# Order of the first step of a unit: TensorE's last sums ahead of the norm's statistics, and ScalarE's copy of u ahead of a decay

### What does this kernel compute?

```python
def mamba_block(x, ...):                       # x = rmsnorm(h, norm_w[l])
    xi, z = split(x @ in_proj.T)
    xi = silu(causal_conv4(xi) + cb)
    dt, Bm, Cm = split(xi @ x_proj.T)
    dt = softplus(dt @ dt_proj.T + dt_b)
    dA = exp(dt[..., None] * A)                # the decay
    dBu = dt[..., None] * Bm * xi[..., None]   # u = dt * xi
    # over time: h = dA * h + dBu;  y = sum over states of h * C
    y = (y + xi * D) * silu(z)                 # the gate
    return y @ out_proj.T                      # added to h
```

### What was edited?

On TensorE, step 0 of a unit has its work in another order. Before: `ss` chunk 0, the sum of tile 0 of the old unit's last step, `ss` chunk 1, the sum of tile 1. After: both sums, then both chunks. All other steps keep their order. On ScalarE, in steps 15 and 31, `copy_u` stands ahead of the first of the step's two decays, where it stood behind it. No instruction and no wait is added or removed.

```diff
 # TensorE, unit()
-                for e in range(GT):
-                    if e < len(todo):
-                        chunk(i, p, todo[e], before)
-                        before = (i, todo[e])
-                    if s or not early(i, 1):
+                if s == 0:
+                    for e in range(GT):
+                        if not early(i, 1):
+                            state_sum(*old, e)
+                    for m in todo:
+                        chunk(i, p, m, before)
+                        before = (i, m)
+                else:
+                    for e in range(GT):
+                        if e < len(todo):
+                            chunk(i, p, todo[e], before)
+                            before = (i, todo[e])
                         state_sum(*old, e)
 # ScalarE, unit()
-                if go:
-                    decay(*nxt, 0)
                 if s == NS - 1:
                     copy_u(i, 1)
                 elif s == STEPS - 1 and ahead:
                     copy_u(i + 1, 0)
+                if go:
+                    decay(*nxt, 0)
                 for m in todo[:1]:
                     take_chunk(i, p, m)
```

### Where does the old version spend its time?

The page is one execution under the profiler, slowest core; times in us unless marked ns, Lnnn a source line. Parts: engine busy times, 40 slices in busy tenths (PEclk is TensorE's granted clock), DMA queues, the critical chain, the costliest instruction groups (busy, mean ns, idle before and its releaser), DMA issues. The chain is left out here.

```text
span 2428.6 us, 22885 instructions
## 1 busy us (share of the span) xinstructions
PE 2151.9 (89%) x6128; PEld 1103.4 (45%) x6128; DVE 2155.8 (89%) x2297; ACT 1615.2 (67%) x2652; POOL 1900.8 (78%) x1202
## 2 busy tenths in 40 slices
PE   7688989898999999898989898989999997777888
PEld 5344535353535454444445453535354543343433
DVE  1799999999999999999999999999999999875552
ACT  4768585868686867777686858586867675433432
POOL 0589898989999898989898989899998989940000
PEclk9799999999989999999999899999899999888999
DMA  2443444444354344444434345342543434410000
GB/s 81 162 148 127 157 144 141 179 151 149 108 194 153 142 152 144 163 149 152 160 137 154 141 140 182 147 147 108 195 156 138 156 139 161 140 35 0 9 9 18
DMA packets 89026, 319.75 MB, mean 132 GB/s; under 512 B 14720, under 2 KB 19264, under 8 KB 88896
## 3 DMA queue, kind: packets, MB, share of 16 engines
q1 hardware_dynamic: 86256, 318.23, 37.2%
q10 hardware_dynamic: 2640, 0.06, 0.1%
HBM read 314.97 MB, written 3.28 MB: 131 GB/s over the span
## 5 line engine op out<-in xcount | busy, mean ns | idle before, releaser
L414 POOL TENSOR_TENSOR arena<-arena 128x1152 f32<-128x1152 f32 x512 | 1347.3, 2631 | 195.5 <-DVE arena L840 195.4
L840 DVE TENSOR_TENSOR_SCAN arena<-arena,ps 128x576 f32<-128x576 f32 x1024 | 1328.4, 1337 | 11.9 <-POOL arena L380 5.1
L506 PE MATMUL ps<-arena,ident 128*128 128x512 f32 x2048 | 1078.7, 640 | 130.6 <-POOL arena L414 82.3
L832 DVE TENSOR_TENSOR ps<-ps,arena 128x576 f32<-128x576 f32 x1024 | 720.4, 750 | 22.9 <-ACT ps L700 22.8
L506 PEld LDWEIGHTS ps<-arena,ident 128*128 128x128 f32 x2048 | 382.4, 199 | 522.2 <-issue 317.7
L692 ACT ACTIVATE arena<-dt,nega 128x575 f32<-128x575 f32 x512 | 378.7, 764 | 0.4
L692 ACT ACTIVATE arena<-arena,nega 128x575 f32<-128x575 f32 x512 | 376.9, 764 | 0.8 <-DVE arena L840 0.5
L496 PE MATMUL ps<-xn,w_in 128*128 128x288 f32 x1024 | 307.6, 427 | 18.8 <-ACT sz L596 10.1
L496 PEld LDWEIGHTS ps<-xn,w_in 128*128 128x128 f32 x1024 | 201.0, 199 | 184.3 <-issue 57.5
L464 PE MATMUL ps<-wexp,conv_diag 128*128 128x288 f32 x992 | 259.8, 405 | 0.0
L380 POOL TENSOR_TENSOR arena<-arena 128x128 f32<-128x128 f32 x512 | 235.4, 460 | 0.1
(11 more groups left out here) (160 smaller groups left out, 1895.8 us busy)
## 6 DMA issues: line engine op xcount, KB each, us to landing
arena<-bc_rows SPq DMA_DIRECT2D x512, 576.0 KB, 4.2
w_in<-in_w_dram SPq DMA_DIRECT2D x4, 1024.0 KB, 5.0
w_out<-out_w_dram SPq DMA_DIRECT2D x4, 512.0 KB, 4.0
arena<-w_dram SPq DMA_DIRECT2D x2, 1024.0 KB, 6.5
outT_dram<-arena SPq DMA_DIRECT2D x8, 256.0 KB, 2.0
h<-xT_dram SPq DMA_DIRECT2D x2, 768.0 KB, 8.9
bc_rows<-rstd SPq DMA_DIRECT2D x16, 72.0 KB, 1.6
h<-xT_dram SPq DMA_DIRECT2D x2, 256.0 KB, 5.0
```

What stands on the lines that cost most here:

```text
L414: nc.gpsimd.tensor_tensor(t[:], t[:], row, ALU.mult).then_inc(c_mul, 1)
L506: mm = nc.tensor.matmul(y_ps[:, lo:lo + MAIN], ident[:], st[s % SLOTS][:, e, 0:MAIN], start=n == 0, stop=n == NS - 1)
L832: nc.vector.tensor_tensor(dbu[:, at], u_ps[:, at], Bs[:, s % ROWS, :], ALU.mult).then_inc(dbu_ok, 1)
L840: nc.vector.tensor_tensor_scan(st[s % SLOTS][:, e, :], dA[s % SLOTS][:, e, :], dbu[:, T * e:T * e + T], 0.0, ALU.mult, ALU.add).then_inc(s ...
```

### How fast was the old version?

| | |
|---|---|
| time, median of 3 runs | 2426.56 us |
| time of the profiled execution | 2430.32 us |
| its span | 2428.6 us |
| granted clock, mean | 0.944 |
| busy: PE / DVE / ACT / POOL | 2151.9 / 2155.8 / 1615.2 / 1900.8 us |
| L840 scan (DVE), x1024 | mean 1337 ns |
| L832 product (DVE), x1024 | mean 750 ns |
| L414 times C (POOL), x512 | mean 2631 ns |
| L692 decay (ACT), x512 and x512 | mean 764 ns |

### What was predicted before the run?

VectorE was taken to bound the kernel where the change acts. From 2426.6 us, minus 36 (gate), minus 8 (copy), plus 8 given back (late statistics, TensorE), it forecast 2391 us, range 2380 to 2406.

### Faster or slower?

The kernel needs nearly the same time, 0.26% less.

The changed kernel takes 2420.07 us (median of 16 runs, 2415.96 to 2425.06) against 2426.9 us for the kernel before on the same chips (16 runs, 2422.3 to 2430.81): ratio 0.9974, 95% interval 0.9966 to 0.9982. It is faster, by 6.8 us, where 35 us were forecast.

What follows compares the result with a forecast made beforehand.

Steps and rivals of the forecast that it cites:

- VectorE bounds the kernel; its two waits are what can be gained.: VectorE busy through nearly every slice; idle almost only at the gate (46.8 us in 15) and ScalarE's copy (22.8 in 23).
- The gate comes 2.6 us earlier in 14 units: 36 us.: Step 0: with the sums first, the gate's wait for the last sum shrinks; gain 14 x 2.6 = 36 us.
- the guess that the longest one belonged to the last unit: Longest gate wait, 8.0 us, put behind the last unit, which has no statistics; the other 38.8 us are over 14.
- The statistics end about 1 us later: Given back: TensorE resumes sums only 1.2 us earlier, VectorE 2.6; 0.6 us a unit charged, 8 us.
- The copy ahead of the decay: 8 us, at step 15.: Copy of u, put before a 0.76 us decay, ends waits of 0.75 us each; counts at step 15, absorbed at 31.
- The rival to slower: Late statistics delay ScalarE's decays and GpSimd's norm; scans wait 3.5 us a unit for state buffers: 2440 us; slower 0.03.

### Why was the prediction wrong?

The forecast was 2391 us, in a range of 2380 to 2406; the kernel takes 2420.07 us, from 2426.9. The direction was right, but not for the reason given: the sums' order, from which 36 us of the gain were to come, makes the kernel slower, and the copy's move, put at 8 us, is what makes it faster.

**The main cause.** The gate's earlier start is worth nothing, since VectorE does not pace the first half of a unit: GpSimd, TensorE and ScalarE do, in a chain that comes back to VectorE at step 15. The change made the gate 3.1 us earlier in the second unit. TensorE went on 1.9 us earlier behind it, but at step 4 it waited 1.09 us for GpSimd's product, before 0.16, and reached the convolution chunk of step 14 only 0.1 us earlier (270.63, before 270.74). ScalarE's copy of u, which VectorE needs at step 15, stands behind that chunk, so VectorE's wait there went from 0.61 to 2.61 us. Two runs show it. With some 21 us of extra products given to VectorE between the gate and step 15 of the changed kernel, it took 2420.43 us, within the noise as much as without them. With the sums' reordering alone, 42 us of the gate's waiting went away and the kernel took 2429.07 us, 3.0 us more than the 2426.02 us of the kernel before beside it.

**"VectorE bounds the kernel; its two waits are what can be gained."** This step failed. It read an engine that is 89% busy, with few waits, as the one that paces. But from step 24 to step 8 of the next unit GpSimd works with no gap but the one at the norm or just behind it, and TensorE is behind it to step 17. VectorE's waits are where it meets them. The profile before held the sign: in every middle unit VectorE waited 0.6 us or more for the copy at step 15, so even with the late gate it was there too early, and an earlier gate could only lengthen that wait. The two waits follow each other on one path and were added up as if each could be gained by itself. As the waits read, the loop closes through TensorE's chunks, the softplus on ScalarE and GpSimd again; no run took the link of TensorE's chunks out by itself.

**"The gate comes 2.6 us earlier in 14 units: 36 us."** The gate came 2.7 us earlier, counted from GpSimd's last product, its waits moved as forecast (46.8 to 11.8 us), and also the guess that the longest one belonged to the last unit held. Only the step from wait to time failed: instead of 36 us gained, the sums' order cost 3.0 us. What a late gate did cost was 0.46 us a unit, GpSimd's wait for the scan behind it.

**"The statistics end about 1 us later", charged with 0.6 us a unit for TensorE.** The delay was seen (1.0 us, counted from GpSimd's last product), but the charge was laid on the wrong engine and set against the wrong gain. It hits GpSimd's multiplication for the norm, which now waits 0.69 us in each unit; that is more than the 0.46 us saved. With that multiplication moved behind the next product the changed kernel took 2413.92 us, 6.2 us less; the profiled executions put the larger part of this in the first unit, and 0.19 us in each of the later ones.

**"The copy ahead of the decay: 8 us, at step 15."** The place was right, the size a little small, and it is the whole gain: with the copy's move alone the kernel took 2415.93 us, 10.1 us less than the 2426.02 us of the kernel before beside it. The forecast gave VectorE's shorter wait as the reason; what makes it count is that here VectorE is on the path of the others. The copy is 0.65 us earlier after the norm in each unit, the gate at step 17 follows it, and TensorE's wait for that gate went from 1.01 to 0.35 us. The longest wait for the copy (6.3 us) belonged to step 15 of the last unit and not to the start, as the forecast took it; that did not change the sum.

**The balance.** Each tried alone, the copy gives 10.1 us and the sums take 3.0, which leaves 7.1; the whole change gives 6.8.

**The rival to slower** was the right mechanism for one half: late statistics hold up GpSimd's norm. Its size, 3.5 us a unit with waits of the scans for free state buffers, was wrong: the scans' waits for TensorE came to 1.4 us in all.

What stays open: what the link between the copy and the chunk of step 14, behind which it stands on ScalarE, is worth by itself. With this link taken away from the changed kernel together with a reordering of step 16, which made the projection behind the gate of step 17 come 1.0 us later, the kernel took 2433.2 us; without that reordering it was not tried.

### What carries over to other kernels?

A wait of the busiest engine is a gain only if nothing behind it is late already. Follow the engine past the wait you mean to remove to the next place where it meets another engine, and ask what that one was doing: if it works without a gap since before the wait, the gain ends there. If the engine already waits there in the profile before, the removed wait only moves to that place. In a kernel of repeating units measure the period of one event, and count the other events from it; a reordering that frees an engine with slack and delays one without it, here by 0.23 us a unit, makes the kernel slower.

### What did the runs show that was not expected?

Two engines at 89% busy and one at 78% can share the pace of a loop, as the waits read here, each with the lead in another stretch of it. The Trainium skill ("Perfetto Trace Analysis", Engine Utilization) expects at least one engine of a well-tuned kernel to approach full utilization. Here the two busiest stand at 89%, but the busy share did not name the engine to relieve: VectorE, at 89%, had at least 21 us free between the gate and step 15 of the changed kernel.

The waits of GpSimd that decided what the sums' order cost, 0.46 and 0.69 us a unit, are some 6 and 10 us in all. The first is hidden in the largest line of GpSimd's waits before the change, 195.4 us for scans in 170 waits, most of which lie where GpSimd is ahead (50.3 us of them are one wait at the start). A total by line does not tell such waits apart; their place in the unit does.
